# One scratch store for sorted rows and pair weights, its places read by one register load, and the dense weights broadcast in quarters over four rounds

## The diff under test

`sorted_rows` and `pair_weights` become two parts of one HBM tensor `store`. The weight places in the block table are counted from the start of `store`, by one more scalar operand of an operation of `count_blocks` that is there already. So the twelve places of six blocks are of one kind, and `load_blocks` loads all twelve, which lie next to each other in `block_places`, by one call of `places` in place of two. The DMAs of a block read the same bytes as before. The pads' places are loaded as before, four at a time.

`spread_weights` gets a `piece` of 0 to 3: half of the partitions and half of the experts, so each DMA moves a quarter of the quad's weights. For quad 0 all four pieces are issued behind the gelu of round 0; for the next quad one piece in each of the rounds of experts 4, 5, 6 and 7. DVE waits for 64 in place of 32 on `wb_loaded`.

```diff
-                def places(row, max_val):
+                def places(row):
...
                 def load_blocks(first, end):
-                    pieces = block_places[0:1, 2 * first:2 * end].rearrange("o (b k) -> o b k", k=2)
-                    rows = places(pieces[:, :, 0], (PAIRS * CAP_BLOCKS + PAIRS - 1) * P * ROW)
-                    weights = places(pieces[:, :, 1], PAIRS * P * PAIR_COLS)
-                    for b, row, weight in zip(range(first, end), rows, weights):
+                    values = places(block_places[0:1, 2 * first:2 * end])
+                    for b, row, weight in zip(range(first, end), values[0::2], values[1::2]):
                         s = b % SLOTS
                         wait(sp, block_stored[s], 16 * (b // SLOTS))
-                        sp.dma_start(block_rows[s][:, :], rows_at(row)).then_inc(block_loaded[s], 16)
-                        sp.dma_start(block_pair[s][:, :],
-                                     weights_flat[bass.ds(weight, P * PAIR_COLS)].rearrange("(p h) -> p h", h=PAIR_COLS))\
-                            .then_inc(block_loaded[s], 16)
+                        sp.dma_start(block_rows[s][:, :], stored(row, ROW)).then_inc(block_loaded[s], 16)
+                        sp.dma_start(block_pair[s][:, :], stored(weight, PAIR_COLS)).then_inc(block_loaded[s], 16)
...
-                def spread_weights(u):
+                def spread_weights(u, piece):
+
+                    half, e = piece // 2, E // 2 * (piece % 2)
                     act.wait_ge(w_saved, 16 * SAVES * (u // BATCH + 1))
                     wait(act, weighted_ready, E * (u - 1))
-                    for half in range(2):
-                        rows = w_rows[E * half:E * half + E, u, :, :].rearrange("e k n -> e (k n)")
-                        act.dma_start(wb[u % 2][D * half:D * half + D, :, :],
-                                      rows.unsqueeze(0).to_broadcast([D, E, T])).then_inc(wb_loaded[u % 2], 16)
+                    rows = w_rows[E * half + e:E * half + e + E // 2, u, :, :].rearrange("e k n -> e (k n)")
+                    act.dma_start(wb[u % 2][D * half:D * half + D, e:e + E // 2, :],
+                                  rows.unsqueeze(0).to_broadcast([D, E // 2, T])).then_inc(wb_loaded[u % 2], 16)
...
                     if r == 0:
-                        spread_weights(0)
-                    if e == 4 and u + 1 < DENSE:
-                        spread_weights(u + 1)
+                        for piece in range(4):
+                            spread_weights(0, piece)
+                    if e >= 4 and u + 1 < DENSE:
+                        spread_weights(u + 1, e - 4)
...
-                            step = nc.vector.tensor_scalar(block_at[:, :, 1], pair_of[:, :], float(P * PAIR_COLS), None, ALU.mult)
+                            step = nc.vector.tensor_scalar(block_at[:, :, 1], pair_of[:, :], float(P * PAIR_COLS),
+                                                           float(WEIGHTS_AT), ALU.mult, ALU.add)
...
-                        dve.wait_ge(wb_loaded[u % 2], 32 * (u // 2) + 32)
+                        dve.wait_ge(wb_loaded[u % 2], 64 * (u // 2) + 64)
```

More of the change, by code:

```diff
@@ L6, in vit_block_program @@
 def vit_block_program(nc, x, tok_w, columns, wq, wk, w1, b1, wr, br, w2, b2, mats, priority, tables, ranks, pads,
-                      w_rows, pair_weights, sorted_rows, block_table, out_sorted, out_dense):
+                      w_rows, store, block_table, out_sorted, out_dense):
     f32 = mybir.dt.float32
@@ L45, in vit_block_program @@
     FIRST_PAIR = [sum(E - 1 - k for k in range(i)) for i in range(E)]
-    CAP = sorted_rows.shape[0] // (PAIRS + 1)
-    CAP_BLOCKS = CAP // P
-    ROW = sorted_rows.shape[1]
+    CAP_BLOCKS = 256
+    CAP = CAP_BLOCKS * P
+    assert CAP >= SPARSE * 4 * N + P
+    ROW = D + 4
+    PAIR_COLS = 2 * P + 3
+    WEIGHTS_AT = (PAIRS + 1) * CAP * ROW
+    LAST_AT = WEIGHTS_AT + PAIRS * P * PAIR_COLS
+    sorted_rows = store[0:WEIGHTS_AT].rearrange("(n r) -> n r", r=ROW)
+    pair_weights = store[WEIGHTS_AT:LAST_AT + P * PAIR_COLS].rearrange("(c p h) -> c p h", p=P, h=PAIR_COLS)
     W_LO, W_HI, RSTD, ID = D, D + 1, D + 2, D + 3
@@ L55, in vit_block_program @@
     HALF_NB = NB // 2
-    PAIR_COLS = pair_weights.shape[2]
     SLOTS = 24
@@ L368, in _, with stored @@
                     .then_inc(table_saved, 16)
-                sorted_flat = sorted_rows.rearrange("n r -> (n r)")
-                weights_flat = pair_weights.rearrange("c p h -> (c p h)")
-                def places(row, max_val):
+                def places(row):
                     _, values = nc.values_load_multi_w_load_instructions(
-                        row, engines=[mybir.EngineType.SP], min_val=0, max_val=max_val, skip_runtime_bounds_check_because=
+                        row, engines=[mybir.EngineType.SP], min_val=0, max_val=LAST_AT, skip_runtime_bounds_check_because=
                         "counted on the chip from at most CAP rows in each pair's region")
                     return values
-                def rows_at(at):
-                    return sorted_flat[bass.ds(at, P * ROW)].rearrange("(p r) -> p r", r=ROW)
+                def stored(at, columns):
+                    return store[bass.ds(at, P * columns)].rearrange("(p r) -> p r", r=columns)
                 for c0 in range(0, PAIRS, 4):
-                    for c, at in enumerate(places(pad_at[0:1, c0:c0 + 4], PAIRS * CAP * ROW), c0):
-                        sp.dma_start(rows_at(at), pads[P * c:P * c + P, :]).then_inc(pads_saved, 16)
+                    for c, at in enumerate(places(pad_at[0:1, c0:c0 + 4]), c0):
+                        sp.dma_start(stored(at, ROW), pads[P * c:P * c + P, :]).then_inc(pads_saved, 16)
                 sp.wait_ge(table_saved, 16)
@@ L1538 @@
         "w_rows": ((2 * E, DENSE, 2, N), f32),
-        "pair_weights": ((PAIRS + 1, PARTS, 2 * PARTS + 3), f32),
-        "sorted_rows": (((PAIRS + 1) * CAP, D + 4), f32),
+        "store": (((PAIRS + 1) * (CAP * (D + 4) + PARTS * (2 * PARTS + 3)),), f32),
         "block_table": ((1, 2 * NB), mybir.dt.int32),
```

## The computation

```python
h = patches(x) @ W.T + b                        # 16x16 patches, 768 -> 64
h = concat([cls_tok, h])                        # 197 tokens
h = h + attention(layernorm(h), Wq, Wk)         # one head, values = the normed input
xn = layernorm(layernorm(h)) * gamma + beta
logits = xn @ Wr + br                           # 8 experts
w = softmax(top2(logits))                       # two experts per token
y = sum over e of w[e] * (gelu(xn @ W1[e] + b1[e]) @ W2[e] + b2[e])
out = h + y
```

## Baseline

| | |
|---|---|
| median of 3 runs | 821.1 us (819.38 to 821.33) |
| the profiled execution | 822.9 us, its span 821.0 us |
| busy share | PE 88%, DVE 68%, ACT 65%, POOL 51% |
| mean granted TensorE clock | 0.937 |
| phase two | from about 502 us of the span to its end |

### One profiled run, no edit

How to read it: one execution, slowest core, us unless ns; L and a number is a source line. 1 busy time by engine, 2 the same in 40 slices (tenths; PEclk the granted TensorE clock), 3 DMA queues, 4 the chain that set the end, 5 groups by cost and what they waited for, 6 DMA issues and landing times.

```text
span 821.0 us, 18102 instructions
## 1 busy us (share of the span) xinstructions
PE 718.8 (88%) x5542; PEld 435.0 (53%) x5542; DVE 559.6 (68%) x1633; ACT 535.6 (65%) x1654; POOL 421.7 (51%) x474
## 2 busy tenths in 40 slices
PE   6999999999999999999999784796979879897971
PEld 3456565565555656556555462354646546554650
DVE  2566678787787877877888864464757657665762
ACT  1476765766766666665776652484959768795970
POOL 0200101375666665574766765054746656564774
PEclk9999999999999999999999955898989999998995
DMA  9658767566563744535543112968586795858540
GB/s 350 251 212 179 246 154 246 151 215 190 163 241 134 266 174 146 234 137 175 208 147 118 38 44 61 202 147 211 138 213 141 195 220 131 202 142 210 134 107 18
DMA packets 97764, 141.44 MB, mean 172 GB/s; under 512 B 51572, under 2 KB 87541, under 8 KB 93685
## 3 DMA queue, kind: packets, MB, share of 16 engines
q1 hardware_dynamic: 76437, 114.97, 45.6%
q10 hardware_dynamic: 9456, 14.32, 7.6%
q0 software_dynamic: 11776, 11.00, 5.0%
HBM read 123.60 MB, written 18.55 MB: 173 GB/s over the span
## 4 chain that ended last, share of the span: by engine, by line
PE 44%; SPq 20%; DVE 16%; DMA 6%; issue 5%; ACT 5%; POOL 1%; POOLq 0%; DVEq 0%; ACTq 0%
PE psum L471 10%; SPq L373 6%; SPq L407 6%; SPq L406 6%; PE psum L510 6%; PE psum L496 5%; PE psum L607 4%; DMA block_pair<-pair_weights 3%; PE psum L484 3%; DVE nmax L1190 2%; DMA out_sorted<-sorted_result,block_rows 2%; PE psum L539 2%; PE psum L541 2%; ACT probs L764 2%; PE psum L622 2%
## 5 line engine op out<-in xcount | busy, mean ns | idle before, releaser
L1443 POOL DMA_INDIRECT out_sorted<-sorted_result,block_rows x176 | 171.2, 973 | 132.1 <-DVE sorted_result L1331 86.0
L1418 POOL DMA_INDIRECT sorted_rows<-rows_all,row_at x192 | 198.5, 1034 | 60.7 <-issue 58.9
L471 PE MATMUL psum<-xt,tok_w_sb 128*64 128x392 f32 x768 | 154.2, 512 | 6.6 <-DMA xt<-x_in 6.6
L1430 POOL TENSOR_TENSOR h_store<-hidden_hi,hidden_lo 128x394 f32<-128x394 f32 x32 | 32.8, 1025 | 175.7 <-DVE hidden_lo L1290 130.9
L865 ACT ACTIVATE pair_gelu<-psum,block_pair 128x128 f32<-128x128 f32 x352 | 97.7, 374 | 28.6 <-PE psum L682 27.5
L755 ACT ACTIVATE probs<-psum,nmax 99x197 f32<-99x197 f32 x256 | 107.2, 430 | 9.9 <-DVE nmax L1190 9.8
L1190 DVE TENSOR_REDUCE nmax<-psum 99x2 f32<-99x394 f32 x128 | 69.0, 559 | 30.4 <-PE psum L484 29.9
L496 PEld LDWEIGHTS psum<-mats_sb,probs 99*99 99x99 f32 x512 | 54.1, 173 | 56.8 <-ACT probs L764 35.6
L1341 DVE TENSOR_SCALAR normed<-block_rows 128x128 f32<-128x128 f32 x176 | 49.2, 283 | 45.4 <-DMA block_pair<-pair_weights 45.1
L1307 DVE SCALAR_TENSOR_TENSOR weighted<-psum,b_sb,wb 128x394 f32<-128x394 f32 x64 | 40.2, 628 | 57.7 <-PE psum L662 46.4
L496 PE MATMUL psum<-mats_sb,probs 99*99 99x99 f32 x512 | 70.2, 272 | 8.9 <-ACT probs L764 8.2
(11 more groups left out here) (185 smaller groups left out, 1514.1 us busy)
## 6 DMA issues: line engine op xcount, KB each, us to landing
xt<-x_in SPq DMA_DIRECT2D x31, 2352.0 KB, 9.4
block_pair<-pair_weights SPq DMA_DIRECT2D x176, 129.5 KB
wb<-w_rows ACTq DMA_DIRECT2D x16, 788.0 KB, 9.4
block_rows<-sorted_rows SPq DMA_DIRECT2D x176, 34.0 KB
sorted_rows<-rows_all,row_at POOLq DMA_INDIRECT x192
out_sorted<-sorted_result,block_rows POOLq DMA_INDIRECT x176, 2.8
xt<-x_in SPq DMA_DIRECT2D x3, 784.0 KB, 6.3
out_dense<-result ACTq DMA_DIRECT2D x7, 197.0 KB, 6.1
```

The lines of the kernel that those rows point to most:

```text
L471: last = nc.tensor.matmul(tok_bank[D * half:D * half + D, 0:2 * PATCHES], tok_w_sb[:, c, :], xt[p][:, c, half, :], start=(c == 0), stop=(c ...
L1418: nc.gpsimd.indirect_dma_start(sorted_rows, bass.IndirectOffsetOnAxis(row_at[:, u // BATCH, r:r + 1], 0), rows_all[:, u, m, :], None).then ...
L1443: nc.gpsimd.indirect_dma_start(out_sorted, bass.IndirectOffsetOnAxis(block_rows[s][:, ID:ID + 1].bitcast(u32), 0), sorted_result[s][:, :], ...
```

## Measured

Faster: a run takes 3.7% less time than it did.

The changed kernel takes 790.7 us, median of 4 runs (786.5 to 795.4), against 821.2 for the kernel before in the same runs. The ratio is 0.963, 95% interval 0.957 to 0.969: faster by 3.7%. The prediction was 786 us with a range of 776 to 805. The profiled execution took 791.8 us, its span 789.9.

A forecast was written before the change was run, and what follows sets the result against it. The prediction took SP's issuing of block loads, slower than TensorE's rounds, and broadcasts delaying those loads to bound phase two. Holes 43.5 - 7 left - 2 first broadcast + 1 tail = 35.5 us off 821.1: 786 us, range 776 to 805.

The forecast's parts named there:

- SP's pace bounds phase two: Phase two: SP needs 3.91 us a round to issue block loads, TensorE 3.64, so SP never builds a reserve.
- The register load: SP in phase two: one load of twelve consecutive places takes 0.6 us, between 0.31 and 2.46; a group takes 6.6.
- Rival (b): SP's register loads: each of twelve places still costs 0.20 us, SP stays the bound; 818 to 803 us, middle 811; chance 0.09.
- The holes: Phase two, steps 5 to 63: of 43.5 us of stalls 7 remain, 1 us a broadcast for quads 1 to 7.
- rival (a): Phase two's block loads: the DMAs become the bound, loads during broadcasts outlast the reserve; 792 to 805 us, middle 800; chance 0.22.
- The rate of full engines: DMA engines in the four rounds carrying quarters: some 244 GB/s when full, from 217 at a share of 0.89; 262 needed.
- The first broadcast: Start of phase two: quad 0's weights compete with earlier block loads and two more DMAs; 2 us lost, between 0 and 4.
- The tail: From step 63 to the end, 34.5 us before: the last blocks are no longer late, 1 us won.
- (c): DVE at a quad's start: the last quarter, issued three rounds later, lands too late; 810 to 830 us; chance 0.04.
- (d): Phase two: neither SP nor the broadcast fills the holes, so the time stays at 821 us; chance 0.04.

## Review

### Why the prediction was right, and where it was off

- *SP's pace bounds phase two*: right. Its lines left the chain of the change, and four runs that kept its register loads as dear (quarters only, one load of twelve spaced, before with quarters every other round, before with 30 buffers) stayed at 0.985 to 0.992.
- *The register load*: forecast 0.6 us between 0.31 and 2.46, measured 0.756. The group of six came to 6.84 us instead of 6.6, under the 7.94 at which SP is level with TensorE.
- Rival (b), each of the twelve places at 0.20, didn't happen. The run with twelve spaced places is what it would have been: 811 forecast, 814.6 measured.
- The Trainium skill's rule ("Runtime: NRT & Kernel Launch", Instruction fetch mechanics) of some 200 ns per register, even in bulk, is told of loads from HBM. Of these loads from SBUF it fits the places that are spaced or don't start on 16 bytes (2.476 us for twelve, 1.267 for six), and not aligned fours (0.756 for twelve); there the measurement decides.
- *The holes*: this step was mis-sized, 7 us forecast and 14.7 left. I let the DMA engines fall 1.1 us behind in four rounds and set this against the whole reserve of 6.0. The reserve came out at that: in the profile after, the median time from the issue of a load of pair weights to its use is 6.0 us (blocks 36 to 155). But the load's own landing has to fit into it, and the chain held three loads for 5.91, 8.64 and 7.63 us. The results that freed their buffers took 7.39, 5.10 and 7.15 us to land where I had counted 2.8, so these loads were issued late as well. So rival (a), a load that lands later than the reserve, is what happened behind three of the seven broadcasts, for 3.6 to 6.1 us each, where I had put 1 at each. DVE's wait for block loads is 16.7 us instead of some 10 for the same reason. Why these three and not the others no run shows.
- The rate of full engines isn't what failed in this step. With 30 buffers, four rounds with quarters went through at 231 to 255 GB/s, and a stretch a little later at 275 instead of the 244 that I took for the most, all without a hole:

```profile
582.90:597.50 14.60, 14.60 (x146) 9.22 (x146) 11.29 (x42) 13.58 (x42) 11.25 (x12) 1.00 1.05 255
588.00:602.60 14.60, 14.60 (x144) 9.22 (x143) 11.23 (x42) 13.58 (x42) 11.25 (x12) 1.00 1.09 275
...
641.10:655.70 14.60, 14.60 (x146) 9.23 (x147) 11.29 (x42) 13.58 (x42) 11.24 (x12) 1.00 1.03 231
```

- *The first broadcast*: forecast 2 us lost. From its first issue to the first weighing step there were 516.13 - 503.6 = 12.5 us against 518.45 - 507.3 = 11.1, so 1.4.
- *The tail*: forecast 1 us won. From step 63 to the end 789.9 - 755.63 = 34.3 against 34.5: 0.2.
- What I didn't forecast: this execution reached the first broadcast 3.7 us sooner than that of before. The profiled executions of the other kernels reached it at 503.9 to 508.5, whichever change they had, so I put it down to the execution. Then the profile adds up: 3.7 - 1.4 - 0.3 (steps 0 to 5) + 28.9 + 0.2 = 31.1 us, as the spans do (821.0 - 789.9). These 3.7 us are luck: no step of mine won them, and they make up for about half of the 7.7 that the holes cost over the forecast. So 790.7 came nearer to 786 than the steps earned.
- *The last quarter late* (c): didn't happen, as DVE waits for a broadcast once only. *Nothing happens* (d): refuted by either part alone.

### What to carry to other kernels

When a queue that only issues work is as slow as the engines it feeds, every disturbance becomes a hole: first make its period shorter than theirs, then look at reserves. Lay out values for register loads consecutively, with each load starting on 16 bytes and a multiple of four long. After that, spreading a burst over more rounds and adding buffers cure the same holes, so measure both before paying for both; and take a queue's pace over its whole run, with the blocked issues, not from a quiet stretch.

### What the runs showed of the hardware that I had not expected

- A register load on SP of consecutive int32 in SBUF costs 0.23 us for each further four if it starts on a multiple of 16 bytes from the start of their tensor (0.30, 0.52, 0.756 us for four, eight, twelve). Six consecutive places cost 0.72 us there, as one four and two single ones would, and 1.27 us if they start 8 bytes off: then all six cost as much as spaced ones.
- A DMA share of about 1.0 isn't one rate. With rows of 272, 1036 and 1576 bytes it went with 223 and 231 GB/s in the change and with 231, 255 and 275 in the run with 30 buffers. So a rate divided by its share, as the 244 from 217 at 0.89, is no limit of the engines.
- The issue of a load on SP took 0.333 us in the median and up to 1.6 now and then; the profile doesn't count it as busy time, and together with the register loads they made 54% of the chain of phase two before.
